# Tree attention on one NeuronCore: the probabilities stay in fp32 and move over V in 32-column tiles

## The chip, the cores and the metric

The kernel runs on one core of one Trainium2 chip. The metric is the device time of one execution in microseconds (us); for the kernel before it is 1282.05 us, the median of three runs (1280.99 to 1282.49).

## The reference

The program is four layers of attention and feed-forward on x of shape [2, 1024, 128], each with a residual and a layer norm behind it. The change touches the third attention, the "tree attention":

```
paths = sigmoid(x @ Wp + bp)                      # 8 heads, 5 levels
agree = pq * pk + (1 - pq) * (1 - pk)             # query, key, level
sim   = cumprod(agree, -1).sum(-1) / 5            # causal mask: -inf above
attn  = softmax(sim, -1)
V     = (x @ Wv).reshape(B, T, 8, 16)
ctx   = einsum('bhqk,bhkd->bhqd', attn, V)
x     = layernorm(x + ctx.reshape(B, T, 128) @ Wo)
```

All inputs and outputs are fp32. T is 1024, so a head of one batch has a 1024 by 1024 causal score matrix.

## The kernel before, in words

Every stage of the program appends its instructions to the five engines' streams in order: ScalarE (ACT), VectorE (DVE), TensorE (PE), GpSimd (POOL) and SyncE (SP). Within an engine the order is that of the program text; between engines, semaphores are counted up and waited for.

`tree_attention` (lines 1474 to 1795) first makes features. PE projects x onto Wp and Wv (L1561, L1568). ACT applies a tanh and copies V (L1688, L1692). DVE expands the five levels of each head to 32 features (L1738, L1740) and splits them into two fp16 parts (L1746 to L1749); between batch 0 and batch 1 of the query features it also makes the low part of V (L1754). PE turns the features (L1582), and ACT and DVE take them out of PSUM (L1696, L1758). A score is then one fp16 matmul of 128 features.

The loop runs over 8 heads and 2 batches, 16 units, written with `Fori` from head 1 on. A unit has five steps, `PACK = [[0], [1], [2], [3, 6], [4, 5, 7]]`: lists of key tiles j of 128 keys. Step e makes the scores of its key tiles against all queries that see them (widths 1024, 896, 768, 896, 1024), keys on the partitions, in one of two pairs of PSUM banks; a causal mask tile is added by a further matmul with the identity (L1601, L1606). ACT takes the exponential into `P` (fp32, L1703). The pieces are then split into a high and a low fp16 part: the high copy by ACT (L1651, steps 0 and 3) or DVE (L1661, steps 1, 2, 4), the low part by DVE (steps 0, 2, 4) or POOL (steps 1, 3), both recorded at L1669:

```
UPPER = ["act", "dve", "dve", "act", "dve"]
LOWER = ["dve", "pool", "dve", "pool", "dve"]
```

PE then computes P times V with P as the stationary operand: for every query tile i and key tile j <= i two matmuls (high and low) against 34 columns, which are V's 16 columns and a column of ones, in a high and a low copy (L1623; 72 matmuls a unit). These of a unit stand in PE's stream behind steps 3 and 4 of the next unit's scores (`ROWS`). DVE adds the halves, takes the reciprocal of the row sum and scales (L1771 to L1774, `norm`). The queue of DVE in the loop is: the splits of a unit, then `norm` of the unit before.

After the last unit, for each of four chunks of 512 tokens: PE turns ctx (L1640), ACT copies it (L1716), PE multiplies by Wo (L1646), DVE adds x (L1789). The layer norm that follows begins on DVE behind the fourth addition (L157).

Of the kernel before, what the change touches and what calls it, by code (L numbers as in the profile page):

```python
# [1473 lines left out]
def tree_attention(nc, sb, sem, k, x, xT, acc, wp_d, bp_d, wv_d, wo_d, xT_ready, banks):  # L1474

# [3 lines left out]
    G = NT * H  # L1487
    wp = sb("t2_wp", [128, H * L], FP32)
# [4 lines left out]
    P16 = sb.big("t2_P16", [128, 2, 2, 36 * 128], FP16)  # L1493
    f = P16.rearrange("p b c n -> p (b c n)").bitcast(FP32)[:, 0:2 * G * 32].rearrange(
        "p (s g n) -> p s g n", s=2, g=G)
    f16 = sb.big("t2_f16", [128, G, 4, 32], FP16)
    fT = sb.big("t2_fT", [128, 2, H, N], FP16)
    v = sb.big("t2_v", [128, NT, H, 2, DH + 1], FP16)
    r = sb("t2_r", [128, TB], FP32)
    spent = f16.rearrange("p g c n -> p (g c n)").bitcast(FP32)  # L1500
    ctx = spent[:, 0:NT * 128].rearrange("p (t d) -> p t d", t=NT)
    ctxT = spent[:, NT * 128:NT * 128 + 1024].rearrange("p (s n) -> p s n", s=2)
    RING = 5
    P = spent[:, NT * 128 + 1024:NT * 128 + 1024 + 1024 * RING].rearrange("p (s n) -> p s n", s=RING)
    lows = sb("t2_lows", [128, TB, DH + 1], FP32)
# [6 lines left out]
    sc, ed, vl = sem("t2_scores"), sem("t2_ed"), sem("t2_v_low")  # L1512
    pvd, cd = sem("t2_pvd"), sem("t2_ctx_done")
    upper = {"act": sem("t2_upper_act"), "dve": sem("t2_upper_dve")}
    lower = {"dve": sem("t2_lower_dve"), "pool": sem("t2_lower_pool")}

    UPPER = ["act", "dve", "dve", "act", "dve"]
    LOWER = ["dve", "pool", "dve", "pool", "dve"]

    def wait_part(eng, sems, who, u, e):  # L1520

        maker = who[e]
        after(eng, sems[maker], who.count(maker) * u + who[:e + 1].count(maker))
# [4 lines left out]
    OFF, place, widths = {}, {}, []  # L1528
    off = 0
    for e, js in enumerate(PACK):  # L1530
        at = 0
        for j in js:
            OFF[j], place[j] = off, (e, at)
            off += 128 * (TB - j)
            at += 128 * (TB - j)
        widths.append(at)
    NE = len(PACK)
    ROWS = [[], [], [], [0, 1, 2, 3, 4, 5], [6, 7]]
    starts = [sum(widths[:e]) for e in range(NE)]
# [7 lines left out]
    def gpsimd(pool):  # L1547
        nc.gpsimd.tensor_scalar(keymask[:, :], k.tri[:, 0, :], -1e30, None, ALU.mult).then_inc(vone, 1)
        for c in range(2):
            nc.gpsimd.memset(v[:, :, :, c, DH:DH + 1], 1.0 - c).then_inc(vone, 1)  # L1550
        with pool.Fori(0, H) as h:
            for b in range(B):
                for e in range(NE):
                    make_lower(pool, nc.gpsimd.tensor_tensor, "pool", h, b, e)

    def tensor(pe):
# [16 lines left out]
        for n in range(2 * NT):  # L1573
            side, t = n // NT, n % NT
            pe.wait_ge(fd, n // TB + 1)
            bk = 6 + n % 2
            if n >= 2:
                wait_taken(pe, n - 2)
            half = banks16[bk]
            for h in range(H):  # L1580
                g = t * H + h
                last = nc.tensor.transpose(half[:, 128 * h:128 * h + 128], f16[:, g, :, :].rearrange("p c n -> p (c n)"),  # L1582
                                           k.identh[:, :])
            last.then_inc(ftr, 1)
# [3 lines left out]
        pe.wait_ge(vl, NCH)  # L1588
        pe.wait_ge(vone, 3)

        def scores(h, b, before=None):

            for e in range(NE):
                n = NE * b + e
                after(pe, ed, NE * 2 * h + n - 1)
                for j in PACK[e]:
                    at = place[j][1]
                    lo, hi = 128 * j, T
                    while lo < hi:
                        m = min(hi - lo, 512 - at % 512)  # L1600
                        last = nc.tensor.matmul(banks[2 * (n % 2) + at // 512][:, at % 512:at % 512 + m],  # L1601
                                                fT[:, 1, bass.ds(h, 1), T * b + 128 * j:T * b + 128 * j + 128].rearrange("p a n -> p (a n)"),
                                                fT[:, 0, bass.ds(h, 1), T * b + lo:T * b + lo + m].rearrange("p a n -> p (a n)"),
                                                start=True, stop=(lo > 128 * j))
                        if lo == 128 * j:
                            last = nc.tensor.matmul(banks[2 * (n % 2) + at // 512][:, at % 512:at % 512 + 128], k.ident16[:, :],  # L1606
                                             keymask[:, :], start=False, stop=True)
                        lo, at = lo + m, at + m
                last.then_inc(sc, 1)
                if before is not None:  # L1610
                    pv(*before, ROWS[e])

        def pv(h, b, rows):
            u = 2 * h + b
            if 0 in rows:
                for maker in sorted(lower):
                    pe.wait_ge(lower[maker], LOWER.count(maker) * (u + 1))
                after(pe, cd, u - 1)
            for i in rows:
                for j in range(i + 1):  # L1620
                    at = OFF[j] + 128 * (i - j)
                    for c in range(2):
                        last = nc.tensor.matmul(banks[4 + b][:, 34 * i:34 * i + 34], P16[:, b, c, at:at + 128],  # L1623
                                                v[:, TB * b + j, bass.ds(h, 1), :, :].rearrange("p a c n -> p (a c n)"),
                                                start=(j == 0 and c == 0), stop=(j == i and c == 1))
            if TB - 1 in rows:
                last.then_inc(pvd, 1)

        scores(0, 0)
        scores(0, 1, before=(0, 0))  # L1630
        with pe.Fori(1, H) as h:
            scores(h, 0, before=(h - 1, 1))
            scores(h, 1, before=(h, 0))
        pv(H - 1, 1, range(TB))
        for c in range(NCH):
            pe.wait_ge(cd, 2 * H)
            if c >= 2:
                pe.wait_ge(cts, c - 1)
            for j in range(4):
                last = nc.tensor.transpose(banks[c % 2][:, 128 * j:128 * j + 128], ctx[:, 4 * c + j, :], k.ident[:, :])  # L1640
            last.then_inc(ctr, 1)
            pe.wait_ge(cts, c + 1)
            if c >= 2:
                pe.wait_ge(s.acc_done, c - 1)
            for j in range(4):
                last = nc.tensor.matmul(banks[2 + c % 2][:, 128 * j:128 * j + 128], ctxT[:, c % 2, 128 * j:128 * j + 128], wo[:, :],  # L1646
                                        start=True, stop=True)
            last.then_inc(mm, 1)

    def act_copy(out, src):  # L1650
        return nc.scalar.activation(out, src, ACT.Copy)  # L1651

    def make_upper(eng, copy, me, h, b, e):
        if UPPER[e] != me:
            return
        u = 2 * h + b
        eng.wait_ge(ed, NE * u + e + 1)
        if me not in UPPER[:e] and (not isinstance(h, int) or h > 0):
            eng.wait_ge(pvd, u - 1)
        hi = P16[:, b, 0, starts[e]:starts[e] + widths[e]]  # L1660
        copy(hi, P[:, e, 0:widths[e]]).then_inc(upper[me], 1)  # L1661

    def make_lower(eng, subtract, me, h, b, e):
        if LOWER[e] != me:
            return
        u = 2 * h + b
        wait_part(eng, upper, UPPER, u, e)
        hi, lo = (P16[:, b, c, starts[e]:starts[e] + widths[e]] for c in range(2))
        subtract(lo, P[:, e, 0:widths[e]], hi, ALU.subtract).then_inc(lower[me], 1)  # L1669

# [14 lines left out]
    def scalar(act):  # L1685
# [4 lines left out]
        for c in range(NCH):  # L1690
            act.wait_ge(vd, c + 1)
            nc.scalar.activation(v[:, 4 * c:4 * c + 4, :, 0, 0:DH].rearrange("p j h d -> p (j h) d"),  # L1692
# [4 lines left out]

        def exps(h, b):
            for e in range(NE):
                n = NE * b + e  # L1700
                act.wait_ge(sc, NE * 2 * h + n + 1)
                wait_part(act, lower, LOWER, 2 * h + b - 1, e)
                nc.scalar.activation(P[:, e, 0:widths[e]], pairs[n % 2][:, 0:widths[e]], ACT.Exp).then_inc(ed, 1)  # L1703
                if e > 0:
                    make_upper(act, act_copy, "act", h, b, e - 1)
            make_upper(act, act_copy, "act", h, b, NE - 1)
        exps(0, 0)
        exps(0, 1)
        with act.Fori(1, H) as h:
            exps(h, 0)  # L1710
            exps(h, 1)
        for c in range(NCH):
            act.wait_ge(ctr, c + 1)
            if c >= 2:
                act.wait_ge(mm, c - 1)
            nc.scalar.activation(ctxT[:, c % 2, :], banks[c % 2], ACT.Copy).then_inc(cts, 1)  # L1716
# [543 lines left out]
```

## Time and profile before

| what | value |
|---|---|
| time of one execution, median of 3 runs | 1282.05 us |
| span of the profiled execution, first to last instruction | 1280.4 us |
| mean granted TensorE clock of the profiled execution | 0.860 of full speed |
| busy: PE, DVE, ACT, POOL | 78%, 77%, 61%, 36% of the span |
| setup of tree attention (first projection to first score) | 737.5 to 787.0 us |
| loop of 16 units | 787.0 to 943.3 us |
| Wo and residual | 943.3 to 960.0 us |

The profile is of one execution. Its own time outside the span is not recorded; the span lies 1.65 us below the median of the three runs. Busy shares are averages over stages that have different limits, so the loop is read by itself: the engine that has no idle time there, and what the others wait for. The granted clock is 1.0 at 2.4 GHz and 0.5 at 1.2 GHz.

### The profile page before, as it was taken

Reading aid. Unit: us, or ns where it says so; the run is one execution under the profiler, and the core shown is the slowest. Engines: PE = TensorE matmul, PEld = TensorE weight load, DVE = VectorE, ACT = ScalarE, POOL = GpSimd, SP = SyncE. Lnnn points to the kernel's source line nnn. Section 1 sums busy time; section 2 is a strip of 40 time slices with the busy share of each in tenths; the row PEclk is TensorE's granted clock in tenths of the full one; section 3 lists DMA queues with packets and bytes.
Section 4 is the critical chain, followed back from the end, with each engine's and each line's share of the span. In section 5 each row is a group of like instructions: output and inputs, shape, how many; then the busy total and the mean of one; then the engine's idle time right before and its main releaser. Section 6 shows DMA issues by size and latency. Waiting matters only on the chain. (4 is left out here: it accounts for less than half of the span.)

```text
span 1280.4 us, 27624 instructions
## 1 busy us (share of the span) xinstructions
PE 1002.9 (78%) x9422; PEld 756.8 (59%) x9422; DVE 979.7 (77%) x2111; ACT 778.8 (61%) x1404; POOL 462.6 (36%) x466
## 2 busy tenths in 40 slices
PE   4999999999997698999852466656654336999995
PEld 2678788787785476677632364434443234676764
DVE  4777777777764878799767776999955776888887
ACT  3566665665665577799642248665625135788886
POOL 3444443443342722223023201544515145344442
PEclk9999999999998699999965578777766675999998
DMA  5000000000000101020000000000000000000001
GB/s 173 2 1 2 0 0 0 0 0 0 0 1 1 33 2 34 18 54 18 1 0 1 0 1 1 1 0 0 0 1 1 0 1 17 10 25 25 25 16 33
DMA packets 22097, 15.90 MB, mean 12 GB/s; under 512 B 2625, under 2 KB 20369, under 8 KB 22034
## 3 DMA queue, kind: packets, MB, share of 16 engines
q1 hardware_dynamic: 22034, 15.09, 4.0%
q8 instruction: 36, 0.59, 0.2%
q14 instruction: 27, 0.22, 0.1%
HBM read 14.03 MB, written 1.05 MB: 12 GB/s over the span
## 5 line engine op out<-in xcount | busy, mean ns | idle before, releaser
L1148 DVE TENSOR_TENSOR area<-area 128x512 f16<-128x512 f32 x256 | 183.9, 762 | 44.0 <-ACT area L1105 40.6
L1099 ACT ACTIVATE area<-psum,m_b1T 128x512 f32<-128x512 f32 x256 | 170.5, 686 | 44.3 <-DVE area L1148 24.0
L1041 PE MATMUL psum<-area 128*128 128x128 f16 x3072 | 196.5, 221 | 1.1 <-DVE acc L1162 1.1
L1041 PEld LDWEIGHTS psum<-area 128*128 128x128 f16 x3072 | 186.0, 99 | 17.8 <-issue 1.3
L1024 PE MATMUL psum<-area 128*128 128x512 f16 x768 | 190.9, 394 | 5.5 <-POOL area L980 5.5
L484 ACT ACTIVATE area<-psum,a_nmax 128x128 f32<-128x128 f32 (+2 forms) x192 | 105.0, 582 | 111.5 <-DVE a_nmax L555 97.1
L400 PE MATMUL psum<-area 128*128 128x129 f32 x1152 | 157.4, 282 | 3.2 <-DVE acc L566 1.8
L600 POOL TENSOR_TENSOR area<-area 128x512 f32<-128x512 f32 x64 | 81.2, 1269 | 213.6 <-DVE area L548 213.5
L555 DVE TENSOR_REDUCE a_nmax<-psum 128x1 f32<-128x128 f32 (+7 forms) x128 | 97.0, 758 | 70.0 <-PE psum L375 68.0
L1105 ACT ACTIVATE area<-area 128x512 f16<-128x512 f32 x256 | 149.6, 623 | 0.0
L400 PEld LDWEIGHTS psum<-area 128*128 128x128 f32 x1152 | 138.6, 192 | 13.3 <-issue 3.9
L974 POOL TENSOR_SCALAR m_w<-m_w 128x256 f32<-128x256 f32 (+1 forms) x48 | 65.6, 1366 | 216.6 <-PE psum L1041 121.1
L1024 PEld LDWEIGHTS psum<-area 128*128 128x128 f16 x768 | 72.8, 101 | 82.4 <-issue 17.8
L1669 POOL TENSOR_TENSOR area<-area 128x896 f16<-128x896 f32 x32 | 74.4, 2342 | 128.7 <-DVE area L1661 128.0
L372 PE MATMUL psum<-area 128*128 128x512 f16 (+3 forms) x576 | 115.9, 329 | 5.2 <-ACT area L456 3.6
L1703 ACT ACTIVATE area<-psum 128x1024 f32<-128x1024 f32 (+2 forms) x80 | 71.6, 942 | 52.2 <-PE psum L1606 50.5
L494 ACT ACTIVATE area<-psum 128x128 f32<-128x128 f32 (+2 forms) x192 | 87.1, 489 | 25.9 <-PE psum L386 25.9
L172 POOL TENSOR_TENSOR ln_rstd<-ln_var_eps,half_exponent 128x4 f32<-128x4 f32 x36 | 37.9, 1053 | 173.2 <-DVE ln_var_eps L162 173.0
L386 PE MATMUL psum<-ident,area 128*128 128x128 f32 x576 | 85.2, 275 | 1.8 <-ACT area L484 0.7
L1669 DVE TENSOR_TENSOR area<-area 128x1024 f16<-128x1024 f32 (+1 forms) x48 | 79.4, 1657 | 5.4 <-ACT area L1651 3.6
L1601 PE MATMUL psum<-area 128*128 (+2 forms) x192 | 63.7, 411 | 18.8 <-ACT area L1703 16.9
L372 PEld LDWEIGHTS psum<-area 128*128 128x128 f16 x576 | 55.2, 98 | 38.5 <-DVE area L548 3.7
(292 smaller groups left out, 1839.5 us busy)
## 6 DMA issues: line engine op xcount, KB each, us to landing
m_w<-L_ffn_W_in SPq DMA_DIRECT2D x16, 256.0 KB, 3.0
m_w<-L_ffn_W_in SPq DMA_DIRECT2D x32, 128.0 KB, 2.2
x<-L_attn_x_in SPq DMA_DIRECT2D x4, 256.0 KB, 5.0
out<-x SPq DMA_DIRECT2D x4, 256.0 KB, 2.3
area<-L_attn_w_aq_in SPq DMA_DIRECT2D x1, 512.0 KB, 6.1
area<-L_attn_w_ak_in SPq DMA_DIRECT2D x1, 512.0 KB, 6.8
area<-c_cos_in SPq DMA_DIRECT2D x1, 512.0 KB, 7.6
area<-c_sin_in SPq DMA_DIRECT2D x1, 512.0 KB, 8.2
```

The source lines that it names most:

```text
L372: last = nc.tensor.matmul(S[slot + half][:, 0:hi - lo], qT[:, qp, b, 128 * i:128 * i + 128], kT[:, kp, b, lo:hi], start=(qp + kp == 0), st ...
L386: last = nc.tensor.transpose(TR[no % 2][:, 128 * j:128 * j + 128], P[:, p % 2, 512 * g + 128 * j:512 * g + 128 * j + 128], k.ident[:, :])
L400: last = nc.tensor.matmul(o, PT[:, no % RING, j, :], vo[:, b, 4 * g + j, 0:129], start=(g == 0 and j == 0), stop=(4 * g + j == ORDER[p]))
L484: last = nc.scalar.activation(P[:, p % 2, 512 * hf:512 * hf + m], S[sl + hf][:, 0:m], ACT.Exp, bias=nmax[:, p % 2:p % 2 + 1])
L494: nc.scalar.activation(PT[:, no % RING, 0:m, :], TR[no % 2][:, 0:128 * m].rearrange("p (j q) -> p j q", j=m), ACT.Copy).then_inc(ptd, 1)
L555: nc.vector.reduce_max(nmax[:, p % 2:p % 2 + 1], pairs[p % 2][:, 0:128 * (ORDER[p] + 1)], AX.X, negate=True).then_inc(maxd, 1)
L1024: last = nc.tensor.matmul(U[n % 4], w1h[:, slot, wp, 128 * f:128 * f + 128], x16[:, xp, 512 * c:512 * c + 512], start=(wp + xp == 0), stop ...
L1041: last = nc.tensor.matmul(Y[l % 2][:, 128 * j:128 * j + 128], hT[:, l % 4, hp, f, 128 * j:128 * j + 128], w2h[:, slot, wp, 128 * f:128 * f ...
L1099: nc.scalar.activation(h32[:, n % 4, :], U[n % 4], ACT.Gelu, scale=1.0 / WS, bias=b1T[:, bass.ds(2 * FB * turn + FB * (l // 4) + f, 1)]).t ...
L1105: nc.scalar.activation(hT[:, l % 4, 0, f, :], h32[:, n % 4, :], ACT.Copy).then_inc(upper_done, 1)
L1148: nc.vector.tensor_tensor(hT[:, l % 4, 1, f, :], h32[:, n % 4, :], hT[:, l % 4, 0, f, :], ALU.subtract).then_inc(low_done, 1)
L1669: subtract(lo, P[:, e, 0:widths[e]], hi, ALU.subtract).then_inc(lower[me], 1)
```

## The change

The split into high and low parts goes: `P` stays fp32 and V is fp32. The roles of the P times V matmul are swapped: V (16 columns, a column of ones, 15 columns of zeros, 32 in all) is stationary and P moves, up to 512 queries at a time. Four heads are worked side by side: head c of the four writes partitions 32c to 32c + 31 of two PSUM banks, so each matmul uses 32 columns of the array. A step n is now one head and one list of `PACK`, ordered as batch, half of the heads, list, head; four steps make a piece, five pieces a group, four groups the whole. A ring of 8 buffers holds P. After each group DVE copies the transposed output, PE turns it back, and DVE scales it. The Wo product of batch 0 is placed in the loop, and its copies and those of batch 1 go from ACT to DVE. All loops are unrolled.

```diff
-    P16 = sb.big("t2_P16", [128, 2, 2, 36 * 128], FP16)
+    f = sb.big("t2_f", [128, 2, G, 32], FP32)
+    P = f.rearrange("p s g n -> p (s g n)").rearrange("p (r n) -> p r n", r=RING)
-    v = sb.big("t2_v", [128, NT, H, 2, DH + 1], FP16)
+    v = sb.big("t2_v", [128, NT, H, M], FP32)
...
+    def where(n):
+        group, e, c = n // GROUP, n % GROUP // HEADS, n % HEADS
+        return group // 2, HEADS * (group % 2) + c, e
...
-        with pool.Fori(0, H) as h:
-            for b in range(B):
-                for e in range(NE):
-                    make_lower(pool, nc.gpsimd.tensor_tensor, "pool", h, b, e)
+        nc.gpsimd.memset(v[:, :, :, DH:DH + 1], 1.0).then_inc(vone, 1)
+        nc.gpsimd.memset(v[:, :, :, DH + 1:M], 0.0).then_inc(vone, 1)
...
+        def scores(n):
+            b, h, e = where(n)
+            after(pe, ed, n - 1)
...
+        def pv(piece):
+            b, h0, e = where(HEADS * piece)
+            pe.wait_ge(ed, HEADS * piece + HEADS)
+            if e == 0:
+                after(pe, ots, HEADS * piece // GROUP)
+            for j in PACK[e]:
+                for half in range(2):
+                    lo, hi = max(128 * j, 512 * half), 512 * half + 512
+                    if lo >= hi:
+                        continue
+                    at = place[j] + lo - 128 * j
+                    for c in range(HEADS):
+                        last = nc.tensor.matmul(OT[half][M * c:M * c + M, lo - 512 * half:hi - 512 * half],
+                                                v[:, TB * b + j, h0 + c, :],
+                                                P[:, (HEADS * piece + c) % RING, at:at + hi - lo],
+                                                start=(j == 0), stop=(j == 4 * half + 3))
+            last.then_inc(pvd, 1)
+
+        def turn_back(group):
+            pe.wait_ge(ots, group + 1)
+            after(pe, cd, group)
+            if group == 2:
+                pe.wait_ge(s.acc_done, 2)
+            for i in range(TB):
+                last = nc.tensor.transpose(banks[6 + i // 4][:, 128 * (i % 4):128 * (i % 4) + 128], OTs[:, 128 * i:128 * i + 128],
+                                           k.ident[:, :])
+            last.then_inc(ott, 1)
...
+        for n in range(STEPS):
+            scores(n)
+            if n % HEADS == 2 and n > HEADS:
+                pv(n // HEADS - 1)
+            if n % GROUP == 4 and n > GROUP:
+                turn_back(n // GROUP - 1)
+            if n == 2 * GROUP + 9:
+                ctx_turned(0, banks[6])
+            if n == 2 * GROUP + 10:
+                project(0, banks[7])
+            if n == 2 * GROUP + 11:
+                ctx_turned(1, banks[6])
+            if n == 2 * GROUP + 13:
+                project(1, banks[7])
+        pv(STEPS // HEADS - 1)
+        turn_back(3)
+        ctx_turned(2, banks[0])
+        ctx_turned(3, banks[1])
+        project(2, banks[2])
+        project(3, banks[3])
...
+        for n in range(STEPS):
+            e = n % GROUP // HEADS
+            act.wait_ge(sc, n + 1)
+            after(act, pvd, n // HEADS - 1)
+            nc.scalar.activation(P[:, n % RING, 0:widths[e]], pairs[n % 2][:, 0:widths[e]], ACT.Exp).then_inc(ed, 1)
...
-                if side == 0 and b == 0:
-                    for c in range(NCH):
-                        dve.wait_ge(vs, c + 1)
-                        vc = v[:, 4 * c:4 * c + 4, :, :, :].rearrange("p j h c n -> p (j h) c n")
-                        nc.vector.tensor_tensor(vc[:, :, 1, 0:DH], banks[2 + c].rearrange("p (g d) -> p g d", d=DH),
-                                                vc[:, :, 0, 0:DH], ALU.subtract).then_inc(vl, 1)
...
+        def take_group(group):
+            b, h0 = group // 2, HEADS * (group % 2)
+            dve.wait_ge(pvd, NE * (group + 1))
+            after(dve, ott, group)
+            link(nc.vector.tensor_copy(OTs[:, 0:512], OT[0]))
+            link(nc.vector.tensor_copy(OTs[:, 512:1024], OT[1]))
+            dve.sem_inc(ots, 1)
+            dve.wait_ge(ott, group + 1)
+            o = turned.rearrange("p (i c n) -> p i c n", c=HEADS, n=M)
+            link(nc.vector.reciprocal(r[:, :, :], o[:, :, :, DH]))
+            nc.vector.tensor_tensor(ctx[:, TB * b:TB * b + TB, DH * h0:DH * (h0 + HEADS)].rearrange("p i (c d) -> p i c d", c=HEADS),
+                                    o[:, :, :, 0:DH], r[:, :, :].unsqueeze(3).broadcast_to([128, TB, HEADS, DH]),
+                                    ALU.mult).then_inc(cd, 1)
...
+        take_group(0)
+        take_group(1)
+        finish(0, banks[6], banks[7])
+        finish(1, banks[6], banks[7])
+        take_group(2)
+        take_group(3)
```

`finish` copies a turned chunk of ctx from PSUM (for ACT before) and adds x to its Wo product; the last two chunks do the same behind `take_group(3)`. `ctx_turned` and `project` are the PE parts of the old Wo loop.

## Rows read from the trace of the kernel before

**Rows 1.** Busy time by engine (with instructions) and granted clock: loop, Wo stretch.

```profile
787.00:943.30 156.30, 97.62 (x1472) 62.33 (x1472) 146.60 (x156) 97.46 (x112) 74.38 (x32) 0.74 0.00 0
943.30:960.00 16.70, 11.99 (x49) 10.07 (x48) 3.81 (x9) 2.39 (x4) 0.00 (x0) 0.50 0.00 0
```

**Rows 2.** Waits of the stage: us in total, times, longest us.

```profile
PE psum L1623 <- DVE area L1669: 40.7, 16, 5.8
ACT area L1703 <- PE psum L1606: 50.5, 16, 3.8
```

**Rows 3.** Groups of the stage: busy us, mean ns of one, idle before and releaser.

```profile
L1669 DVE TENSOR_TENSOR area<-area 128x768 f16<-128x768 f32 x16 | 40.4, 2523 | 0.6
L1669 DVE TENSOR_TENSOR area<-area 128x1024 f16<-128x1024 f32 x32 | 39.1, 1224 | 4.9 <-ACT area L1651 3.6
L1661 DVE CAST area<-area 128x1024 f16<-128x1024 f32 x16 | 37.9, 2371 | 0.0
...
L1703 ACT ACTIVATE area<-psum 128x1024 f32<-128x1024 f32 x32 | 32.7, 1023 | 52.2 <-PE psum L1606 50.5 <-PE psum L1601 1.7
L1703 ACT ACTIVATE area<-psum 128x896 f32<-128x896 f32 x32 | 29.5, 923 | 0.0
...
L1703 ACT ACTIVATE area<-psum 128x768 f32<-128x768 f32 x16 | 13.1, 816 | 0.0
```

**Rows 4.** Timeline of PE and ACT at the first scores: start us, us.

```profile
787.02 0.38 PE L1601 MATMUL psum<-area 128*128 128x512 f16 x1 [0.83 <-ACT area L1696]
787.02 0.10 PEld L1606 LDWEIGHTS psum<-t_keymask,ident 128*128 128x128 bf16 x1
787.23 0.22 PE L1606 MATMUL psum<-t_keymask,ident 128*128 128x128 bf16 x1
...
787.70 1.83 ACT L1703 ACTIVATE area<-psum 128x1024 f32<-128x1024 f32 x2 [0.90 <-PE psum L1601]
...
788.78 0.39 PE L1601 MATMUL psum<-area 128*128 128x512 f16 x1 [0.68 <-ACT area L1703]
```

**Rows 5.** Single lines and groups of other fp32 matmuls: count, durations, first and last start.

```profile
L1646 PE MATMUL psum<-t_wo,area x32: 421/421/580, 946.4 to 958.9; 128*128 128x128 f32 x32
L1289 PE MATMUL psum<-area x64: 222/261/262, 669.3 to 676.4; 68*68 68x8 f32 x64
L1277 PE MATMUL psum<-area x12: 279/648/1033, 653.8 to 659.8; 128*68 128x476 f32 x8, 128*68 128x136 f32 x4
L386 PE MATMUL psum<-ident,area 128*128 128x128 f32 x576 | 85.2, 275 | 1.8 <-ACT area L484 0.7 <-ACT area L494 0.4
L400 PE MATMUL psum<-area 128*128 128x129 f32 x1152 | 157.4, 282 | 3.2 <-DVE acc L566 1.8
```

**Rows 6.** Busy time and granted clock (third number from the end) of other stretches.

```profile
653.80:658.60 4.80, 4.77 (x8) 1.94 (x9) 1.85 (x3) 0.73 (x1) 0.00 (x0) 0.50 0.00 0
658.60:660.00 1.40, 1.40 (x5) 0.42 (x3) 1.33 (x3) 0.00 (x0) 0.00 (x0) 1.00 0.00 0
737.50:744.40 6.90, 6.90 (x35) 6.90 (x34) 0.49 (x1) 1.07 (x2) 0.00 (x0) 0.50 0.01 2
530.00:535.00 5.00, 4.11 (x40) 2.55 (x39) 4.39 (x14) 4.87 (x9) 1.41 (x1) 1.00 0.37 107
```

**Rows 7.** Timeline of the setup around V's low part.

```profile
753.77 2.48 DVE L1754 TENSOR_TENSOR area<-psum,area 128x512 f16<-128x512 f32 x4
...
765.29 1.94 ACT L1696 ACTIVATE area<-psum 128x1024 f16<-128x1024 f16 x2 [2.58 <-PE psum L1582]
```

**Rows 8.** Timeline from the last P times V on.

```profile
941.10 2.22 PE L1623 MATMUL psum<-area 128*128 128x34 f16 x72 [5.79 <-DVE area L1669]
...
944.61 1.11 PE L1640 MATMUL psum<-ident,area 128*128 128x128 f32 x4 [1.29 <-DVE area L1774]
...
946.41 2.07 PE L1646 MATMUL psum<-t_wo,area 128*128 128x128 f32 x8 [0.69 <-ACT area L1716]
...
959.36 0.69 DVE L1789 TENSOR_TENSOR acc<-psum,x 128x512 f32<-128x512 f32 x1 [2.92 <-PE psum L1646]
```

More of the change, by code:

```diff
@@ L1511, in tree_attention @@
     fd, ftr, fts_a, fts_v = sem("t2_fd"), sem("t2_f_tr"), sem("t2_fT_act"), sem("t2_fT_dve")
[L1512 to L1523, printed above, removed]
+    sc, ed, pvd = sem("t2_scores"), sem("t2_ed"), sem("t2_pieces_done")
+    otd, ots, ott, cd = sem("t2_group_done"), sem("t2_group_copied"), sem("t2_group_tr"), sem("t2_ctx_done")
     ctr, cts, mm = sem("t2_ctx_tr"), sem("t2_ctxT_set"), sem("t2_mm")
@@ L1527, in tree_attention @@
     PACK = [[0], [1], [2], [3, 6], [4, 5, 7]]
-    OFF, place, widths = {}, {}, []
-    off = 0
+    place, widths = {}, []
     for e, js in enumerate(PACK):
@@ L1537, in tree_attention @@
     NE = len(PACK)
-    ROWS = [[], [], [], [0, 1, 2, 3, 4, 5], [6, 7]]
-    starts = [sum(widths[:e]) for e in range(NE)]
+    STEPS = B * H * NE
+    GROUP = HEADS * NE
+    OT = banks[4:6]
+    def where(n):
+        group, e, c = n // GROUP, n % GROUP // HEADS, n % HEADS
+        return group // 2, HEADS * (group % 2) + c, e
     def sync(sp):
@@ L1587, in tensor @@
         pe.wait_ge(vs, NCH)
-        pe.wait_ge(vl, NCH)
         pe.wait_ge(vone, 3)
[L1591 to L1634, printed above, removed]
-        for c in range(NCH):
-            pe.wait_ge(cd, 2 * H)
-            if c >= 2:
-                pe.wait_ge(cts, c - 1)
+        def scores(n):
+            b, h, e = where(n)
+            after(pe, ed, n - 1)
+            pair = 2 * (n % 2)
+            for j in PACK[e]:
+                at, lo, hi = place[j], 128 * j, T
+                while lo < hi:
+                    m = min(hi - lo, 512 - at % 512)
+                    out = banks[pair + at // 512]
+                    last = nc.tensor.matmul(out[:, at % 512:at % 512 + m], fT[:, 1, h, T * b + 128 * j:T * b + 128 * j + 128],
+                                            fT[:, 0, h, T * b + lo:T * b + lo + m], start=True, stop=(lo > 128 * j))
+                    if lo == 128 * j:
+                        last = nc.tensor.matmul(out[:, at % 512:at % 512 + 128], k.ident16[:, :], keymask[:, :],
+                                                start=False, stop=True)
+                    lo, at = lo + m, at + m
+            last.then_inc(sc, 1)
@@ new lines, in turn_back, with ctx_turned @@
+        def turn_back(group):
[7 more added lines that the diff above has]
+            last.then_inc(ott, 1)
+        def ctx_turned(c, bank):
+            pe.wait_ge(cd, 2 * (c // 2) + 2)
@@ L1645, in tensor @@
             for j in range(4):
-                last = nc.tensor.matmul(banks[2 + c % 2][:, 128 * j:128 * j + 128], ctxT[:, c % 2, 128 * j:128 * j + 128], wo[:, :],
+                last = nc.tensor.matmul(bank[:, 128 * j:128 * j + 128], ctxT[:, c, 128 * j:128 * j + 128], wo[:, :],
                                         start=True, stop=True)
             last.then_inc(mm, 1)
[L1650 to L1669, printed above, removed]
+        for n in range(STEPS):
[12 more added lines that the diff above has]
+                project(1, banks[7])
@@ L1758, in vector @@
             nc.vector.tensor_copy(out, taken).then_inc(fts_v, 1)
-        def splits(h, b):
-            for e in range(NE):
-                make_upper(dve, nc.vector.tensor_copy, "dve", h, b, e)
-                make_lower(dve, nc.vector.tensor_tensor, "dve", h, b, e)
-        def norm(h, b):
-            u = 2 * h + b
-            dve.wait_ge(pvd, u + 1)
-            o = banks[4 + b][:, 0:34 * TB].rearrange("p (i c n) -> p i c n", c=2, n=DH + 1)
-            link = k.links.in_loop(dve, norm_links, u, 3)
-            after(dve, cd, u)
-            link(nc.vector.tensor_copy(lows[:, :, :], o[:, :, 1, :]))
-            link(nc.vector.tensor_tensor(lows[:, :, :], lows[:, :, :], o[:, :, 0, :], ALU.add))
-            link(nc.vector.reciprocal(r[:, :], lows[:, :, DH]))
-            nc.vector.tensor_tensor(ctx[:, TB * b:TB * b + TB, bass.ds(h * DH, DH)], lows[:, :, 0:DH],
-                                    r[:, :].unsqueeze(2).broadcast_to([128, TB, DH]), ALU.mult).then_inc(cd, 1)
@@ L1776, in vector @@
-        norm_links = k.links.count
-        splits(0, 0)
-        splits(0, 1)
-        norm(0, 0)
-        with dve.Fori(1, H) as h:
-            splits(h, 0)
-            norm(h - 1, 1)
-            splits(h, 1)
-            norm(h, 0)
-        norm(H - 1, 1)
-        k.links.count += 3 * 2 * H
-        for c in range(NCH):
-            dve.wait_ge(mm, c + 1)
-            nc.vector.tensor_tensor(acc[:, 4 * c:4 * c + 4, :], banks[2 + c % 2].rearrange("p (j d) -> p j d", j=4),
+        def take_group(group):
[11 more added lines that the diff above has]
+                                    ALU.mult).then_inc(cd, 1)
```

68 lines of the change are left out of this document (29 added, 39 removed).

## The prediction

> **What bounds the kernel now.** Only the tree attention changes, so I read its stage alone. First the busy time by engine: in the loop's 156.3 us DVE is busy 146.6, ACT 97.5, PE 97.6, POOL 74.4, and the mean granted clock is 0.74 [rows 1]. DVE has all but no idle time, so it is the bound, with a unit every 156.3 / 16 = 9.8 us. The waits agree: PE stands 40.7 us before L1623 for DVE's low parts, and ACT then 50.5 us for PE's scores [rows 2]. The groups say what DVE does: the low parts of 768 and 1024 columns and the high copies [rows 3]. The 768-wide subtraction takes 2.52 us while the 1024-wide takes 1.22, and a 1024-wide copy 2.37. Behind the loop come 16.7 us of Wo in which PE waits and works by turns at clock 0.50 [rows 1, 8].
>
> **What goes.** DVE's splits, ACT's high copies, POOL's low parts and the 16 `norm` calls leave the loop, and with them its bound. DVE keeps four `take_group` calls and two `finish` calls, under 20 us in all. The SP queue's four loads are unchanged. POOL gets one longer memset some 50 us before the scores need it: no cost, and if it were late PE would wait for it once. ACT keeps 80 exponentials of 1.02, 0.92 and 0.82 us [rows 3]. Two in a row took 1.83 us where their sum is 1.95 [rows 4], so over the five widths the mean is 0.94 us and one follows the other after 0.94 - 0.11 = 0.83, 66 us in all. ACT can't be the bound unless PE is very fast.
>
> **Setup.** V's low part took DVE 2.48 us between the two batches of query features; ACT then waited 2.58 us for the second batch's [rows 7]. Everything behind runs at ACT's pace, so that wait shrinks by 2.5 us: -2.5. Below nothing: 0, if the later features hold ACT up.
>
> **PE in the new loop.** It becomes the bound; I cost one piece, four scores and one P times V, of which there are 20.
>
> Scores. A 512-column fp16 matmul streams in 0.21 us (787.02 to 787.23 [rows 4]), one column per cycle at 2.4 GHz. A step has (4608 + 1024 mask columns) / 5 = 1126 columns on average, 0.47 us. ACT starts 0.68 us after PE did, 0.2 us behind the last column [rows 4]. There are two score buffers, so the third score waits for the first exponential: 0.47 + 0.20 + 0.94 + 0.06 = 1.67 us (the 0.06 is from 788.72 to 788.78 [rows 4]). The fourth waits for the second exponential, 0.83 later: 2.50, and ends at 2.97 us. During the P times V that follows ACT runs dry, so each piece starts so.
>
> P times V. An fp32 matmul stands as two rows: 32 for 16 matmuls at L1646 [rows 5]. Eight of them, 128 columns each, take 2.07 us at clock 0.50 [rows 8]; less the last one's pipeline of some 0.2 us that is 0.23 each, or two cycles per column and row. So four cycles per column: 4608 columns x 4 heads x 4 / 5 = 14746 cycles, 6.14 us a piece at 2.4 GHz, if one matmul follows the other. That is the upper bound. The lower is all four heads at once, 1.54. No row shows two matmuls side by side, so this is the open price. I take the middle, 3.07: the two rows of one fp32 matmul use the same 32 columns and must follow each other, and PE starts its matmuls in the order of its stream (score, mask [rows 4]), so the second half of head c can run beside the first half of head c + 1, two at a time and not four.
>
> Weight loads. A 68-column fp32 load and its short matmul repeat every 7.2 / 64 = 0.113 us at clock 0.50 [rows 5], so a 32-column load is some 0.03 us at full clock; 384 of them are 10 us if bare, nothing if hidden. I take nothing: the mask's load starts at 787.02 while the score matmul of 787.02 still streams [rows 4].
>
> The skill's page "TensorE: Matmul & The Clock Gate" (Trainium skill, Part 3, on what overlaps) speaks against it: a weight load overlaps matmuls in flight only where the row group differs, and here all four tiles use all rows. By that rule P times V would stay serial and the result 1314 us; with the overlap it is 1253. The load at 787.02 uses the same rows as the running matmul, so the trace does not bear the rule out for full-width tiles; for 32-column tiles no row shows it.
>
> Changing the width of the tiles: bounds 0 and, twice a piece, the emptying of the array, which is 0.38 recorded less 0.21 streamed = 0.17 us [rows 4]. I take the upper, 0.34.
>
> One piece: 2.97 + 3.07 + 0.34 = 6.38 us; 20 are 127.6.
>
> Other PE work in the loop: three `turn_back` of 8 transposes at 85.2 / 576 = 0.148 [rows 5] are 3.6 us. PE waits there for DVE's two copies (0.69 each, as at L1789 [rows 8]) with the next scores queued behind; the third score would wait 1.67 anyway, so the 1.5 us cost nothing more. Two `ctx_turned` (4 x 0.148) and two `project` (8 rows at 157.4 / 1152 = 0.137 [rows 5]) are 3.4 us. The other new waits cost nothing: an exponential waits for the P times V of two pieces earlier, which stands in PE's stream ahead of the scores that it needs anyway; the first P times V of a group waits for DVE's copies, which end four steps earlier; DVE's own queue has nothing late behind its waits. Unrolling takes away register work on PE's queue that was covered by DVE, and adds instructions to fetch, which I cost at nothing as PE stood idle before the 1152 rows of L400 for 3.2 us in all [rows 5]. Sum of the loop: 127.6 + 7.0 = 134.6 against 156.3: -21.7.
>
> **Clock.** I take 2.4 GHz for PE. It will be busy for some 85% of the loop with gaps under 0.8 us; a stretch with 4.11 of 5 us busy kept 1.00 [rows 6]. Against it: 40-column fp32 matmuls kept PE 100% busy for 6.9 us at 0.50 [rows 6]. For it: L1277, fp32 with 68 stationary and 476 moving columns, ran at 0.50 and then at 1.00 [rows 5, 6]; P times V is nearer to that, in moving columns.
>
> **Tail.** From the last P times V to the last addition: two copies 1.5, eight transposes at the low clock 2.2, reciprocal and scaling 1.2 (a guess by the 0.69 of a 512-column DVE operation), two `ctx_turned` 2.0, two `project` 4.0, the addition 0.7, handoffs 0.2: 11.8 us, against 943.3 to 960.0 = 16.7: -4.9. At full clock it would be 3.9 less.
>
> **Sum.** -2.5 - 21.7 - 4.9 = -29.1. The profiled execution spans 1280.4, which gives 1251.3; the median of the runs lies 1.65 higher, so 1252.9. The likeliest case's own range: bare loads +10, tile changes from -7 to +7, tail -4: 1238 to 1270.
>
> **Rivals.**
>
> Four at once. If PE lets each head's columns run on their own, P times V is 1.54: piece 4.85, loop 97.0 + 7.0 = 104.0, -52.3 - 7.4 = -59.7: 1222. For it: the columns are disjoint and nothing but order ties them. Against: the order. The page "TensorEngine Tiling (Array Packing)" of the Trainium skill (Performance Considerations) gives up to four times for 32 columns; no run here shows it.
>
> Not side by side, slower. If fp32 matmuls of different columns follow one another, the four heads are side by side in the layout alone: piece 2.97 + 6.14 + 0.34 = 9.45, loop 189.0 + 7.0 = 196.0, +39.7 - 7.4 = +32.3: 1314. For it: no row shows two matmuls at once, and every row pair so far follows the one before. The page's rule on weight loads leads here too. Against: outputs and weights are disjoint. It decides where a piece grows by 29.1 / 20 = 1.46, to a P times V of 4.53 us, an overlap of under 1.36.
>
> Low clock. If 32-column tiles don't lift the clock, scores take 0.94 and P times V 6.14 though two run at once. Fourth score: the second ends at 1.88, its exponential starts at 2.08 and ends 3.02, the score runs 3.08 to 4.02; piece 4.02 + 6.14 + 0.34 = 10.5, loop 210 + 14 = 224, +67.7 - 7.4 = +60: 1342. For it: the 40-column stretch at 0.50 and the loop's 0.74 [rows 1, 6]. Against: L1277.
>
> **How the numbers follow.** Two at a time 0.50, four at once 0.16, not side by side 0.16, low clock 0.10, mixtures between (clock dropping at times, an overlap near 1.4) 0.08. A measurement tells 0.2%, 2.6 us, from no change. Faster: 0.50 + 0.16 + 0.05 = 0.71; within 0.2%: 0.03; slower: 0.16 + 0.10 = 0.26. Cases of both signs are wide apart; to leave out no more than 0.2 the range takes in the fast end of four at once (1218) and the serial case (1316), and leaves out the low clock and what is beyond.
>
> **What would show it.** In the changed profile: DVE's busy share in the loop falls to some 15%; PE is the engine without idle time; matmuls of one fp32 row pair start 0.43 us apart for 512 columns with the next head's first row beside the second; the clock stands near 1.00. From the first exponential to the last P times V I expect 134 us, and the first score 2.5 us earlier. A spacing of one row after the other proves the serial rival, four starts within 0.43 us the fast one, and 0.50 in the clock the low one. Wrong in small: an ACT that never runs dry, or PE waiting at `turn_back`.

## The result, and the profile after

The changed kernel takes 1215.15 us (median of four runs, 1214.37 to 1215.78) against 1281.52 (1280.71 to 1282.49) for the kernel before in the same series. The ratio is 0.9487 with a 95% interval of 0.9468 to 0.9506: 66.4 us faster. The forecast was 1252.9 and its range ended at 1218, so the time lies below the range. The rival "four at once" had named 1222.

In the spans of the profiled executions, 1280.4 and 1212.6 us, the 67.8 us lie here:

| stretch | before, us | after, us | gain | forecast |
|---|---|---|---|---|
| start to first score | 787.0 | 784.4 | 2.7 | 2.5 |
| loop: first score to last P times V | 156.3 | 99.8 | 56.5 | 21.7 |
| tail: from there to the layer norm | 16.7 | 9.1 | 7.5 | 4.9 |
| rest | 320.4 | 319.2 | 1.2 | 0 |

The loop after is counted to the last columns of P times V (784.36 to 884.18), 0.2 us short of the end that the view gives the last row.

The busy time by engine of loop and tail in the changed kernel has the columns of [rows 1]: stretch, length, then busy us and instructions of PE, PEld, DVE, ACT and POOL, granted clock, DMA share, GB/s.

```profile
784.40:884.40 100.00, 86.05 (x752) 38.58 (x752) 10.06 (x16) 69.85 (x80) 0.00 (x0) 1.00 0.00 1
884.40:893.40 9.00, 5.56 (x32) 4.80 (x32) 5.18 (x9) 0.00 (x0) 0.00 (x0) 0.81 0.00 0
```

(The tail's row begins 0.2 us after that end.) DVE, which was the bound with 146.6 of 156.3 us, is busy for 10.06. PE is now the busiest with 86 of 100, ACT next with 70, and the clock stands at 1.00 where it was 0.74. No engine is without idle time. The waits of the stage (us in total, times, longest) say why:

```profile
PEld psum L1579 <- ACT area L1681: 28.3, 44, 1.0
ACT area L1681 <- PE psum L1579: 18.1, 15, 2.3
ACT area L1681 <- PE psum L1582: 10.1, 9, 1.3
PE psum L1579 <- ACT area L1681: 9.7, 22, 0.6
```

PE's score matmuls (L1579) wait for exponentials (L1681) that empty the two score buffers, and the exponentials wait for scores: the two engines take turns, as the piece of the forecast had it. (The first row is for weight loads, most of which stood early behind the same exponentials; PE's own idle time there is the fourth row.)

The first P times V shows what the forecast had wrong. Timeline of PE and its weight loads (PEld):

```profile
790.21 0.16 PEld L1599 LDWEIGHTS psum<-area 128*32 128x32 f32 x8 [0.21 <-issue]
790.21 1.92 PE L1599 MATMUL psum<-area 128*32 128x512 f32 x16
790.67 0.13 PEld L1599 LDWEIGHTS psum<-area 128*32 128x32 f32 x4 [0.30 <-issue]
791.10 0.13 PEld L1599 LDWEIGHTS psum<-area 128*32 128x32 f32 x4 [0.30 <-issue]
792.07 0.39 PE L1579 MATMUL psum<-area 128*128 128x512 f16 x1
```

Sixteen rows (four heads, four rows each) are over in 1.92 us. Cut to the first 35 ns of this stretch the same view holds four matmul starts, all of 512 columns; four heads have one first row each:

```profile
790.21 0.64 PE L1599 MATMUL psum<-area 128*32 128x512 f32 x4
790.21 0.13 PEld L1599 LDWEIGHTS psum<-area 128*32 128x32 f32 x4 [0.21 <-issue]
```

The next loads of four follow 0.46 and 0.43 us later, the time of one 512-column fp32 row at 2.4 GHz (1024 cycles, 0.427 us). So four heads run abreast (the rows don't name their head; this is read from the widths and the order of the program). The groups by form agree (busy us, mean ns of one, idle before):

```profile
L1599 PE MATMUL psum<-area 128*32 128x512 f32 x192 | 24.5, 596 | 1.1 <-ACT area L1681 1.1
L1599 PE MATMUL psum<-area 128*32 128x384 f32 x64 | 6.7, 492 | 0.0
L1599 PE MATMUL psum<-area 128*32 128x256 f32 x64 | 5.0, 385 | 0.0
L1599 PE MATMUL psum<-area 128*32 128x128 f32 x64 | 3.3, 279 | 0.0
L1681 ACT ACTIVATE area<-psum 128x1024 f32<-128x1024 f32 x32 | 30.8, 1025 | 10.3 <-PE psum L1582 5.3 <-PE psum L1579 5.0
```

A 512-column row takes PE 24.5 / 192 = 0.128 us of busy time; one alone holds its columns for 0.429 (measured with heads outermost, below).

From the start of a P times V to the end of its last columns, taken as the start of the next score less 0.1 us of handover, the five lists of `PACK` take 1.76, 1.54, 1.33, 1.55 and 1.76 us: 1.59 on average, the forecast's 3.07 halved. The scores between two of them take 2.90 to 3.66, 3.28 on average without the two stretches that hold Wo, where 2.97 + 0.34 = 3.31 was forecast.

The tail, to be read beside [rows 8]:

```profile
882.42 1.93 PE L1599 MATMUL psum<-area 128*32 128x512 f32 x24 [1.11 <-ACT area L1681]
884.42 0.69 DVE L1723 COPY area<-psum 128x512 f32<-128x512 f32 x1 [19.10 <-PE psum L1599]
885.95 1.09 PE L1611 MATMUL psum<-ident,area 128*128 128x128 f32 x8 [1.60 <-DVEq L1725]
888.22 1.97 PE L1618 MATMUL psum<-ident,area 128*128 128x128 f32 x8 [1.18 <-DVE area L1729]
890.12 2.57 PE L1626 MATMUL psum<-t_wo,area 128*128 128x128 f32 x16
892.73 0.69 DVE L1751 TENSOR_TENSOR acc<-psum,x 128x512 f32<-128x512 f32 x1 [0.20 <-PE psum L1626]
```

The eight turns take 1.09 us and not the 2.2 that I took for the low clock: it fell later, and stands at 0.81 on average where it was 0.50.

### The profile page after: what moved, and what is told of

It is laid out like the page before. It is cut to its first block and busy times, and to the rows that moved or that the text cites. A ratio compares the mean times of both kernels' runs of the same rounds, so it can differ in the third digit from the quotient of the medians.

```text
span 1212.6 us, 25169 instructions
## 1 busy us (share of the span) xinstructions
PE 984.8 (81%) x8686; PEld 727.3 (60%) x8686; DVE 841.7 (69%) x1967; ACT 747.9 (62%) x1368; POOL 388.7 (32%) x434
## 5 line engine op out<-in xcount | busy, mean ns | idle before, releaser
L1681 ACT ACTIVATE area<-psum 128x1024 f32<-128x1024 f32 (+2 forms) x80 | 69.8, 938 | 28.4 <-PE psum L1579 18.1
L191 ACT ACTIVATE x<-acc,ln_shift,ln_rstd 128x128 f32<-128x128 f32 x112 | 45.6, 482 | 54.5 <-POOL ln_shift L176 54.5
L184 PE MATMUL psum<-ident,x 128*128 128x128 f32 x96 | 26.8, 434 | 62.0 <-ACT x L191 62.0
L386 PEld LDWEIGHTS psum<-ident,area 128*128 128x128 f32 x576 | 65.8, 141 | 17.1 <-ACT area L494 6.8
```

The lines of the kernel that those rows point to most:

```text
L386: last = nc.tensor.transpose(TR[no % 2][:, 128 * j:128 * j + 128], P[:, p % 2, 512 * g + 128 * j:512 * g + 128 * j + 128], k.ident[:, :])
```

## The experiments

In what follows "stage" is the time from the first score to the first layer-norm statistics: 172.95 us before, 108.98 after. The first score of programs with the same setup starts anywhere from 780.8 to 784.4 us, so for runs with one execution the stage is compared, not only the whole. The stage itself was 108.0, 109.0 and 110.2 us in three executions of the changed kernel; their loops take the same 99.8, and the tails differ (see the Wo experiment). "Lists" are the P times V of the five lists of `PACK`, measured as above.

### The order of the matmuls

The failed step said that PE starts its matmuls in the order of its stream. The changed kernel interleaves the heads (head innermost), so it can't tell order from concurrency. The first two experiments change the order alone: all matmuls of a head together, and two heads at a time.

```diff
-            for j in PACK[e]:
-                for half in range(2):
-                    ...
-                    for c in range(HEADS):
+            for cs in ((0,), (1,), (2,), (3,)):       # second run: ((0, 1), (2, 3))
+              for j in PACK[e]:
+                for half in range(2):
+                    ...
+                    for c in cs:
```

> Only the order of the P times V matmuls of a piece changes: all of head 0's first, then head 1's, 2's, 3's. Theory (only neighbours in the stream that use other columns run together): rows of one head follow one another, P times V takes 5.1 to 6.1 us a piece where it took 1.59 in the changed kernel, so 70 to 90 us more: 1285 to 1305 us. Rival (each group of 32 columns has its own queue, so order doesn't matter): 1215 us, with P times V still 1.6 us a piece.

> Order again: heads 0 and 1 alternate through the piece, then heads 2 and 3. Theory (neighbours run together, as many as use different columns, first row beside first row): two at a time, P times V 3.2 us a piece, 20 x 1.6 = 32 us more than the changed kernel: 1247 us. This is the case that the forecast of 1253 was worked out for, so it also tests the other terms of the sum. Rival (own queues, order doesn't matter): 1215 us.

Heads outermost took 1229.66 us (one run; before 1280.75), stage 123.81; two by two 1214.89, stage 112.59. Neither theory stands. The timeline of P times V with heads outermost, one row for each of the five lists:

```profile
789.62 1.94 PE L1600 MATMUL psum<-area 128*32 128x512 f32 x16
794.30 1.73 PE L1600 MATMUL psum<-area 128*32 128x384 f32 x16
798.82 1.52 PE L1600 MATMUL psum<-area 128*32 128x256 f32 x16
803.57 2.44 PE L1600 MATMUL psum<-area 128*32 128x128 f32 x24
809.34 4.58 PE L1600 MATMUL psum<-area 128*32 128x512 f32 x24
```

The first three lists, with four rows a head, are as fast as in the changed kernel (1.92, 1.71, 1.50 by the same view), though all of head 0 stands ahead of head 1 in the stream. The last two, with six rows a head, are slower: 2.27 and 4.41 us in place of 1.55 and 1.76. The row starts of the trace show where the next head begins. (The head is worked out: in list 5 a head has two rows each of 512, 384 and 128 columns, so a third start of 512 columns belongs to the next head.)

```
list 5 (head, columns, start in us)    list 4
0  512  809.338                        0  128  803.568
0  512  809.792  (second fp32 row)     0  128  803.701
0  384  810.221                        0  512  803.810
1  512  810.227                        1  128  803.816
```

Head 1 starts 6 ns behind the third of head 0's six rows, and heads 2 and 3 do the same behind the third row of the head before, at 811.115 and 812.003. That fits a new theory: each group of 32 columns holds four rows, the running one among them; PE hands rows out in the order of its stream, and where the next row's group is full, all behind it stands still. With four rows a head it never stalls; with six it does until head 0's third row runs and its sixth is handed out. The two rows ahead of the third take 0.24 us in list 4 and 0.88 in list 5, by the starts above; three such waits and the 1.55 and 1.76 us of the changed kernel make 2.27 and 4.40, against 2.27 and 4.41. Two by two, heads 2 and 3 wait once, for two rows of the first pair: 0.24 + 1.55 = 1.79 and 0.88 + 1.76 = 2.64 us; 1.79 and 2.64 were measured (1.96 and 2.81 in the view, which adds the last row's pipeline), and the first three lists are those of the changed kernel:

```profile
800.81 1.96 PE L1600 MATMUL psum<-area 128*32 128x128 f32 x24
806.10 2.81 PE L1600 MATMUL psum<-area 128*32 128x512 f32 x24
```

### Two tests of the four-row queue

The first makes heads outermost, but in two parts: the first two matmuls (four rows) of each head, then the rest.

```diff
-            for j in PACK[e]:
-                for half in range(2):
-                    ...
-                    for c in range(HEADS):
+            todo = [(j, half) for j in PACK[e] for half in range(2) if ...]
+            for part in (todo[:2], todo[2:]):
+                for c in range(HEADS):
+                    for j, half in part:
+                        ...
```

> Heads outermost, a piece cut behind its first two matmuls a head, so that a head never has more than four fp32 rows in a row in the stream. Theory (each group of 32 columns has a queue that holds four rows; PE hands rows out in order and stops where the next row's queue is full): all pieces run four abreast, 1.76, 1.55, 1.33, 1.55 and 1.76 us (with heads outermost and six rows in a row the last two were 2.27 and 4.41), about 1215 us. Rival (overlap depends on how far apart the heads stand in the stream): the last two lists stay well above, near 1225 us.

It took 1212.52 us, stage 108.33. Its fourth and fifth list are back at the speed of four abreast:

```profile
802.79 1.74 PE L1598 MATMUL psum<-area 128*32 128x128 f32 x24
807.86 1.95 PE L1598 MATMUL psum<-area 128*32 128x512 f32 x24
```

The second asks whether the queue counts rows or columns: heads outermost, with every matmul but those of key tile 0 cut into two of half the columns, so that a head has 4, 8, 8, 12 and 12 rows with the same columns in all.

```diff
-                    for c in range(HEADS):
-                        last = nc.tensor.matmul(...hi - lo...)
+                        m = (hi - lo) // (1 if j == 0 else 2)
+                        for lo in range(lo, hi, m):
+                            last = nc.tensor.matmul(...m...)
```

> Heads outermost, and each matmul but those of key tile 0 is cut into two of half the columns: 4 rows in a row a head in the first list, 8 in the second and third, 12 in the last two, the same columns in all. Theory (a queue of four rows a column group): a head starts when all but four rows of the head before have started, which gives 1.76, 3.41, 2.56, 4.69 and 6.19 us for the five lists, 18.6 us a group instead of 7.95, 4 x 10.7 = 43 us more: 1258 us. Rival (the queue holds an amount of columns or of time, not rows): as with heads outermost and whole matmuls, 1230 us.

1259.76 us, stage 153.54; lists 1.78, 3.57, 2.72, 4.89 and 6.39 against the 1.76, 3.41, 2.56, 4.69 and 6.19 of the theory. The first list, uncut, stays fast; the second, which with four rows a head had 1.73 by the timeline, more than doubles with the same columns:

```profile
789.59 1.95 PE L1601 MATMUL psum<-area 128*32 128x512 f32 x16
794.27 3.74 PE L1601 MATMUL psum<-area 128*32 128x192 f32 x32
800.81 2.89 PE L1601 MATMUL psum<-area 128*32 128x128 f32 x32
806.92 5.06 PE L1601 MATMUL psum<-area 128*32 128x64 f32 x48
```

So it isn't columns that are counted. Of list 4's twelve rows of head 0, the ninth starts at 808.033 and head 1's first at 808.040 (head 1's ninth at 809.150, head 2's first at 809.156): again when the last four are in the queue. As every fp32 matmul is two rows, four rows can't be told here from two matmuls, or from these with their weight loads. Only fp32 tiles of 128 by 32 were tried.

Two more programs meant for this question (on record as e6 and e7) ran with the edit not in force: their lists are those of the changed kernel to 0.01 us, so they are that kernel once more. They took 1216.06 and 1211.63 us: that is how far single executions of one program lie apart.

### V's low part back in the setup

The subtraction that made V's low part goes back to its place, into a buffer that nothing reads, with its semaphore.

```diff
+                if side == 0 and b == 0:
+                    for c in range(NCH):
+                        dve.wait_ge(vs, c + 1)
+                        nc.vector.tensor_tensor(low[...], banks[2 + c]..., v[...], ALU.subtract).then_inc(vl, 1)
```

> The low part of V is made again on DVE, into a buffer that nobody reads. Theory (the feature copies wait for DVE there): the first score starts 2.5 us later than in the changed kernel, at about 786.9 us of the span, and the time is 2.5 us longer, 1217.7 us. Rival (the gain in the setup came from elsewhere): first score stays at 784.4 us.

1216.19 us; the first score starts at 787.07 where the changed kernel's starts at 784.36 and the old one's at 787.02. As that position differs by up to 3.5 us among programs with the same setup, the setup is better counted from its first projection. The changed kernel, then this run:

```profile
738.17 0.49 PE L1542 MATMUL psum<-t_wp,xT 128*128 128x40 f32 x2
784.36 0.38 PE L1579 MATMUL psum<-area 128*128 128x512 f16 x1 [0.83 <-ACT area L1676]
```

```profile
737.92 0.49 PE L1544 MATMUL psum<-t_wp,xT 128*128 128x40 f32 x2
787.07 0.38 PE L1582 MATMUL psum<-area 128*128 128x512 f16 x1 [0.83 <-ACT area L1679]
```

That is 46.19 us and, with the subtraction back, 49.15; the old kernel has 49.29 (737.73 to 787.02), and the nine other runs without the subtraction 46.2 to 46.8. ACT has its wait of [rows 7] back:

```profile
753.95 2.48 DVE L1721 TENSOR_TENSOR area<-psum,area 128x512 f16<-128x512 f32 x4
765.35 1.02 ACT L1679 ACTIVATE area<-psum 128x1024 f16<-128x1024 f16 x1 [2.56 <-PE psum L1564]
```

The whole shows only 1 us of it, which is within what single executions differ by; the length of the setup and ACT's wait of 2.56 us show it.

### P times V cut in two

With P times V at 1.59 us, what remains is the taking of turns: ACT runs dry during each P times V. This experiment cuts it in two, one part behind the second score of a piece, the other behind the fourth; `turn_back` and the Wo steps move by a step or two.

```diff
-            if n % HEADS == 2 and n > HEADS:
-                pv(n // HEADS - 1)
+            if n % 2 == 1 and n > HEADS:
+                pv(n // HEADS - 1, n % HEADS // 2)
```

> Each piece's P times V is cut in two, one part behind the second and one behind the fourth score of the next piece, and the turns of ctx move two steps. Theory (ACT runs dry during P times V because there are only two score buffers, so PE and ACT take turns): a piece costs PE 4 x 0.47 + 1.59 + 4 x 0.1 = 3.9 us instead of 5.0, the loop about 80 to 85 us instead of 99.8, the time about 1198 to 1203 us. Rival (the loop is bound by PE's own work with its changes of tile width): two more changes a piece, 20 x 0.2 = 4 us longer, 1219 us.

1206.3 us (median of four, 1203.66 to 1206.72) against 1280.75, ratio 0.9421 (0.9398 to 0.9445): a further gain of 0.7% on the changed kernel's ratio, with intervals that don't overlap. It lies 3 us above the expected 1198 to 1203. The loop takes 92.4 us instead of 99.8:

```profile
783.60:876.00 92.40, 87.30 (x752) 36.92 (x752) 10.06 (x16) 70.73 (x80) 0.00 (x0) 1.00 0.01 1
```

```profile
ACT area L1683 <- PE psum L1579: 11.5, 19, 1.0
ACT area L1683 <- PE psum L1582: 7.5, 10, 1.5
PE psum L1579 <- ACT area L1683: 2.1, 8, 0.6
```

ACT's two waits fall from 28.2 to 19.0 us, PE's from 9.7 to 2.1, and PE is busy 94% of the loop: now it is the nearest to a bound, and what it does besides scores and P times V (`turn_back`, Wo) has no gap left to lie in. That is where the missing 3 us went, so far as these rows tell. With Wo taken out (the two edits together, below) this loop is some 2.3 us shorter, where the changed kernel's was 1.7 us shorter; `turn_back` was not tried by itself.

### Wo of batch 0 back behind the loop

```diff
-            if n == 2 * GROUP + 9:
-                ctx_turned(0, banks[6])
...
         pv(STEPS // HEADS - 1)
         turn_back(3)
+        ...
```

> The Wo product of batch 0 goes from the loop to the tail, the rest as in the changed kernel. Theory (in the loop most of it lies where PE would wait for ACT; phases with it were 4.57 and 3.02 us against 2.96 and 2.90 without, so it cost 1.7 us there): the loop gets 1.7 us shorter, the tail some 4 us longer (two chunks of turning and two products more on PE, 1.0 + 2.5 us), 1217.5 us. Rival (it costs the loop what it saves the tail): 1215 us.

1212.93 us (median of four, 1211.17 to 1214.09) against 1280.48, ratio 0.9473 (0.9449 to 0.9498). This overlaps with the changed kernel's interval: no difference that can be told. Loop and tail:

```profile
782.90:881.00 98.10, 83.50 (x728) 35.74 (x728) 7.30 (x12) 69.61 (x80) 0.00 (x0) 1.00 0.01 1
881.00:891.20 10.20, 6.76 (x63) 6.21 (x56) 7.53 (x13) 0.00 (x0) 0.00 (x0) 1.00 0.00 0
```

The loop is 1.7 us shorter, the tail only 1.1 longer although it does twice the Wo work. But its granted clock is 1.00 here and was 0.81 in the profile of the changed kernel, and that differs from execution to execution. The tails of the two further executions of the changed kernel (e6, then e7), with the same instructions:

```profile
883.60:894.00 10.40, 6.96 (x40) 5.91 (x32) 5.14 (x9) 0.00 (x0) 0.00 (x0) 0.67 0.00 0
882.20:890.40 8.20, 4.41 (x40) 3.58 (x32) 5.04 (x9) 0.00 (x0) 0.00 (x0) 1.00 0.00 0
```

At a clock of 1.00 on both sides the longer tail costs 10.2 - 8.2 = 2.0 us and the loop gives back 1.7. So Wo inside the loop bought some 0.3 us at most, less than these runs can tell.

The two edits together:

> The halved pieces (each P times V in two parts) and the Wo product of batch 0 in the tail. Theory (with halved pieces PE has hardly an idle moment in the loop, so the 3.4 us of Wo count there in full, and in the tail they cost 4): the same as the halved pieces alone, 1206 us within 2. Rival (the Wo product disturbs the loop more than its own time, by its waits for DVE): 1202 us or less.

1204.17 us (median of four, 1203.98 to 1207.28) against 1281.9, ratio 0.9414 (0.938 to 0.9448): the same as the halved pieces alone within their intervals. Loop and tail, in stretches of 90.1 and 11.5 us:

```profile
780.90:871.00 90.10, 84.84 (x728) 33.93 (x727) 7.30 (x13) 70.46 (x80) 0.00 (x0) 1.00 0.01 1
871.00:882.50 11.50, 8.13 (x56) 7.70 (x56) 7.85 (x13) 0.00 (x0) 0.00 (x0) 0.85 0.00 0
```

This tail has the instructions of the one before, which took 10.2 us at a clock of 1.00. The two versions with halved pieces beat both kernels.

## Why the prediction was wrong, and where it was right

**Right.** DVE was the bound of the loop and left its path. The setup's term was 2.5 and measured 2.7 by the position of the first score (2.4 to 3.1 by the length of the setup), for the reason given: the wait of ACT went and came back with the subtraction. The scores' part of a piece, with the change of widths, was 3.31 and measured 3.28; PE and ACT take turns as described. The two parts of the 3.31 were not measured apart, and the 3.28 holds what shows of the `turn_back` calls, so that the sum agrees to 0.03 is in part luck. The clock was taken at 2.4 GHz and stood at 1.00 in the whole loop, although the nearest narrow row, the 40-column stretch of [rows 6], had 0.50: the choice was right, but rows stood on both sides of it. Bare weight loads were taken at nothing, and they hide.

**The step that failed** is P times V at 3.07 us, with its reason that "PE starts its matmuls in the order of its stream" and so "two at a time and not four". It measured 1.59, near the lower bound of 1.54 that the forecast had beside it. What failed is the step from order to overlap: on all that these runs show, rows are handed out in order, but each group of 32 columns starts them by itself from a queue of four. Heads outermost shows it: head 1 runs while three rows of head 0, all earlier in the stream, have not started. The rows that were at hand before [rows 4] were matmuls on the full width, which all share one set of columns, and said nothing on this. I had called it the open price and then let an argument about order, with no row of narrow tiles behind it, choose the middle.

The rule weighed there, by the page "TensorE: Matmul & The Clock Gate" of the Trainium skill (Part 3), that a weight load overlaps running matmuls only where the row group differs, is not borne out: all four tiles use all 128 rows, eight of the sixteen loads stand in the first 0.16 us at 790.21 beside the first four rows, and the matmuls run four abreast. The same part of that page of the Trainium skill has matmuls start strictly in the order of the program; across groups of columns the row starts with heads outermost (head 1 at 810.227, ahead of three rows of head 0) show otherwise. The rate of up to four times, which the Trainium skill's page "TensorEngine Tiling (Array Packing)" gives for a dimension of at most 32 (Overview, Theoretical Speedup), agrees: 6.14 / 1.59 = 3.9, where 6.14 is the forecast's estimate for one tile after the other.

**The sum put right.** From 1252.9:

| term | forecast | measured | change of the sum, us |
|---|---|---|---|
| P times V, 20 of | 3.07 | 1.59 | -29.6 |
| scores and widths, 20 of | 3.31 | 3.28 | -0.6 |
| rest of the loop (other PE work) | 7.0 | 2.4 | -4.6 |
| tail | 11.8 | 9.1 | -2.7 |
| setup | -2.5 | -2.7 | -0.2 |
| rest | 0 | -1.2 | -1.2 |

Together 1214.0; the profiled execution took 1214.37, the median 1215.15. (The 2.4 is what 20 pieces of 1.59 + 3.28 leave of the 99.8, so the sum closes by the way it is made.) The other PE work was costed in full though PE had idle time to put it in: the scores that go with a `turn_back` take 3.66 us where the scores behind the two lists before, which have more columns, take 3.39 and 3.50, so of its 1.09 us some 0.3 show, or a little more; the two Wo stretches cost 1.7 us in place of 3.4. The tail's clock was taken low from its first instruction; that term depends on the execution, as the tails of 10.4 and 8.2 us show.

**The range.** The rival had the mechanism and 1222, and the range took in its fast end at 1218. That left it no room for the mis-sized small terms, which all erred to the same side (7.3 us for the PE work and the tail). The likeliest case's own range has a slip: 1252.9 less 7 and 4 is 1242, not 1238. The stated range doesn't rest on it.

**The other rivals.** "Not side by side" and "low clock" fell with the first rows of the profile after: four starts in 35 ns, and clock 1.00.

## What to carry to other kernels

Where tiles of different columns run side by side, order the stream so that no group gets more than four rows before the others have theirs: going round the heads was right, and heads outermost cost some 14 us with six rows a head and some 45 with up to twelve (four times the sum of the five lists, less that of the changed kernel). Where two engines take turns over two buffers, cut a long block on one of them so that the other doesn't run dry meanwhile: that gave 9 us by the medians, 7.4 of the stage, for no change in the work. And work moved from a tail into a loop is worth only what the tail loses less what the loop grows: here 2.0 less 1.7 us. Before such a difference is read from one profile, look whether the tail's clock was the same on both sides.

## What the runs showed of the hardware

TensorE can run ahead in one group of columns while earlier rows of another wait. All the runs fit one theory, which was put on record before the runs that tested it: four fp32 rows (or two matmuls of two rows) of 128 by 32 tiles are held for each group, the fifth stops the stream, and the group behind starts 6 to 7 ns after room is made. Four abreast, a round of 512 columns takes 0.43 us, as long as one row alone (0.429), and a whole P times V runs at 3.9 times the rate estimated for one tile. The other surprise was the clock of the tail: in three executions of the same program it stood at 0.81, 0.67 and 1.00 (means over parts at 1.00 and at 0.50), and the tail took 9.1, 10.4 and 8.2 us. What decides between them was not tried. Whether other types and tile widths have the same queue was not tried either.
